# Quaternion attention beside the FFN: 128-row bias matmuls, earlier evacuation, moved product steps, smaller weight pieces

## What was changed

The three one-row matmuls (`ones_row` of 1x128 times a bias or carry row of 1x1024) become matmuls with 128 rows: `row0` has ones in its first row and zeros below, and the bias and carry tiles are 128 rows, zero below the first. The four running sums of a mid pass move from steps 9 to 12 to steps 7 to 10, and each is evacuated by ScalarE right behind the silu of the same step, where it was behind the next step's silu. Ten product steps, not six, run ahead of a mid pass; the second products (`retrieve`) begin at step 11, not 13, and the statistics of their result are taken in steps 20 to 23, not after step 23. The carry is updated after them. The first block's layernorm moves from pass 6 to pass 5, `down(6, 1)` goes behind its keys and values as in other passes, and the bias row of pass 3 is finished after the residual of `down(3, 0)`. Wo, Wk and Wv arrive in 24 pieces of 1024 columns spread over weight pieces 40 to 155, where 12 pieces of 2048 went in fours at 60, 80 and 100; TensorE waits for Wk and Wv at pass 6 only. Two unused constants go.

```diff
           (0, 2, 1), (1, 2, 1), (0, 3, 0), (1, 3, 0), (0, 3, 1), (1, 3, 1)]
-NB0 = 6
+NB0 = 10
...
-                carry_bf = TB("carry_bf", [1, 1024], BF16)
-                bkp = TB("bkp", [1, 1024], BF16)
-                bvp = TB("bvp", [1, 1024], BF16)
-                bias = TB("bias", [1, 1024], BF16)
+
+                carry_bf = TB("carry_bf", [128, 1024], BF16)
+                bkp = TB("bkp", [128, 1024], BF16)
+                bvp = TB("bvp", [128, 1024], BF16)
+                bias = TB("bias", [128, 1024], BF16)
+                row0 = TB("row0", [128, 128], BF16)
...
+                def norm_block(p):
+                    return 0 if p == 5 else p - 6 if 7 <= p <= 13 else None
...
                             if p < 7:
                                 xload("B", 4 * (p + 1) + i)
-                            elif fronts(p):
-                                xload("1", 4 * (p - 6) + i)
+                            elif norm_block(p):
+                                xload("1", 4 * norm_block(p) + i)
                         for i in range(4):
                             rload(p, 0, i)
                         if p < 7:
                             E.wait_ge(gu_ok, 24 * p + 24)
                             for i in range(4):
                                 turn("B", 4 * (p + 1) + i, lnT)
-                        if p == 6:
+                        if p == 5:
                             for i in range(4):
                                 xload("1", i)
...
+                    E.memset(row0[:, :], 0.0).then_inc(one_ok, 1)
+                    E.wait_ge(one_ok, 2)
+                    E.memset(row0[0:1, :], 1.0).then_inc(one_ok, 1)
+                    for r in (bkp, bvp, bias, carry_bf):
+                        E.memset(r[:, :], 0.0).then_inc(one_ok, 1)
...
-                        if m == 40:
-                            E.dma_start(bcol[:, :], dlnb[:, :]).then_inc(cw_ok, 16)
-                            E.dma_start(gcol[:, :], dlng[:, :]).then_inc(cw_ok, 16)
-                            E.dma_start(carry[:, :], dbo[:, :]).then_inc(cw_ok, 16)
-                            E.dma_start(bkp[:, :], dbk[:, :]).then_inc(cw_ok, 16)
-                            E.dma_start(bvp[:, :], dbv[:, :]).then_inc(cw_ok, 16)
-                        if m in (60, 80, 100):
-                            for j in range(4):
-                                s = slice(j * 2048, (j + 1) * 2048)
-                                dst, src = {60: (Wgo, dWo), 80: (Wk, dWk), 100: (Wv, dWv)}[m]
-                                E.dma_start(dst[:, s], src[:, s]).then_inc(cw_ok, 16)
+                        if m == 36:
+                            E.wait_ge(one_ok, 7)
+                            for dst, src in ((bcol, dlnb), (gcol, dlng), (carry, dbo)):
+                                E.dma_start(dst[:, :], src[:, :]).then_inc(cwo_ok, 16)
+                            for dst, src in ((bkp, dbk), (bvp, dbv)):
+                                E.dma_start(dst[0:1, :], src[:, :]).then_inc(cwo_ok, 16)
+                        if m % 5 == 0 and 40 <= m < 160:
+                            j = (m - 40) // 5
+                            dst, src = ((Wgo, dWo), (Wk, dWk), (Wv, dWv))[j // 8]
+                            c = slice(j % 8 * 1024, j % 8 * 1024 + 1024)
+                            E.dma_start(dst[:, c], src[:, c]).then_inc(cwo_ok if j < 8 else cwk_ok, 16)
...
                             if mids(p):
                                 for i in range(NB0 + 3 * hc, min(28, NB0 + 3 * hc + 3)):
                                     bound(b, i)
-                                if fronts(p) and 9 <= hc <= 12:
-                                    xstats("1", 4 * (p - 6) + hc - 9)
-                                if hc >= 13:
-                                    for i in range(3 * (hc - 13), min(28, 3 * (hc - 13) + 3)):
+                                if norm_block(p) and HM <= hc < HM + 4:
+                                    xstats("1", 4 * norm_block(p) + hc - HM)
+                                if hc >= HM + 4:
+                                    for i in range(3 * (hc - HM - 4), min(28, 3 * (hc - HM - 4) + 3)):
                                         retrieve(b, i)
-                                if hc == 23:
-                                    carry_on(b)
+                                if hc >= 20:
+                                    if hc == 20:
+                                        E.wait_ge(qs, 28 * (2 * b + 2))
+                                    t = 4 * b + hc - 20
+                                    stats("r", t, bb[:, t % 4 * 1024:t % 4 * 1024 + 1024])
                         if p < 7:
                             negmean("B", 4 * (p + 1), 4, p + 2)
+                        if mids(p):
+                            negmean("r", 4 * b, 4, b + 1)
+                        if norm_block(p):
+                            negmean("1", 4 * norm_block(p), 4, norm_block(p) + 1)
+                            ones_plus(norm_block(p))
+                        if mids(p):
+                            carry_on(b)
+                        for i in range(4):
+                            residual(p, 0, i)
...
                             E.wait_ge(bias_ok, 3)
                             E.memset(carry[:, :], 0.0).then_inc(bias_ok, 1)
-                            E.memset(carry_bf[:, :], 0.0).then_inc(bias_ok, 1)
-                            E.wait_ge(bias_ok, 5)
-                        if p == 6:
+                            E.wait_ge(bias_ok, 4)
+                        if p == 5:
                             for t in range(4):
                                 xstats("1", t)
-                        if mids(p):
-                            E.wait_ge(qs, 28 * (2 * b + 2))
-                            for t in range(4 * b, 4 * b + 4):
-                                stats("r", t, bb[:, t % 4 * 1024:t % 4 * 1024 + 1024])
-                            negmean("r", 4 * b, 4, b + 1)
-                        if fronts(p):
-                            negmean("1", 4 * (p - 6), 4, p - 5)
-                            E.tensor_scalar(r1p[:, 4 * (p - 6):4 * (p - 5)], rstd["1"][:, 4 * (p - 6):4 * (p - 5)],
-                                            1.0, None, ALU.add).then_inc(r1p_ok, 1)
-                        for i in range(4):
-                            residual(p, 0, i)
+                            negmean("1", 0, 4, 1)
+                            ones_plus(0)
                         if mids(p):
                             for t in range(4 * b, 4 * b + 4):
                                 rest(t)
                                 if t % 4:
                                     negmean("2", t - 1, 1, t)
                             negmean("2", 4 * b + 3, 1, 4 * b + 4)
-                        if p == 6:
-                            for i in range(4):
-                                residual(p, 1, i)
                         if fronts(p):
                             norms(p - 6)
                             unit(p - 6)
                             for i in range(NB0):
                                 bound(p - 6, i)
-                        if p != 6:
-                            for i in range(4):
-                                residual(p, 1, i)
+                        for i in range(4):
+                            residual(p, 1, i)
...
-                            if mids(p) and 10 <= hc <= 13:
-                                t = 4 * b + hc - 10
+                            if mids(p) and HM <= hc < HM + 4:
+                                t = 4 * b + hc - HM
...
-                            i = E.matmul(ps[:, h], ones_row[:, :], bias[0:1, h], start=False, stop=True,
+                            i = E.matmul(ps[:, h], row0[:, :], bias[:, h], start=False, stop=True,
...
-                                i = E.matmul(psX[j][:, h], ones_row[:, :], brow[0:1, h], start=False, stop=True,
+                                i = E.matmul(psX[j][:, h], row0[:, :], brow[:, h], start=False, stop=True,
...
-                            m = E.matmul(psX[0][:, h], ones_row[:, :], carry_bf[0:1, h], start=False, stop=True,
+                            m = E.matmul(psX[0][:, h], row0[:, :], carry_bf[:, h], start=False, stop=True,
...
-                            if mids(p) and 9 <= hc <= 12:
-                                running(4 * b + hc - 9)
-                            if mids(p) and hc == 13:
+                            if mids(p) and HM <= hc < HM + 4:
+                                running(4 * b + hc - HM)
+                            if mids(p) and hc == HM + 4:
...
-                            E.wait_ge(cw_ok, 16 * 17)
+                            E.wait_ge(cwo_ok, 16 * 13)
...
                         if p == 6:
-                            down(p, 1)
-                            E.wait_ge(bias_ok, 5)
+                            E.wait_ge(bias_ok, 4)
                             E.wait_ge(gs_ok, 8)
```

(56 more changed lines are left out.)

## What the kernel has to compute

```python
x = x + attn_a(layernorm(x))    # 8 query heads over one K and V of 128 columns
x = x + ffn(layernorm(x))       # silu(x @ wg.T) * (x @ wu.T) @ wd.T, hidden 3072, int weights / 127
x = x + attn_b(layernorm(x))
x = x + ffn(layernorm(x))       # the same weights again

def attn_b(x):
    keys = (x @ Wk.T + bk).reshape(B, L, 256, 4)
    keys = keys / max(norm(keys, axis=-1), 1e-12)
    values = (x @ Wv.T + bv).reshape(B, L, 256, 4)
    memory = cumsum(quat_mul(values, keys), axis=1)
    r = quat_mul(memory, quat_conj(keys)).reshape(B, L, 1024) / sqrt(positions)
    return (layernorm(r) * ln_g + ln_b) @ Wo.T + bo
```

## Baseline

| | |
|---|---|
| time, median of 3 | 4184.85 us (4165.52 to 4239.76) |
| the profiled execution's own time | 4161.37 us |
| its span (slowest core) | 4159.8 us |
| TensorE busy | 3883.8 us (93%) |
| weight loads / VectorE / ScalarE / GpSimd busy | 1611.6 / 1721.3 / 1735.6 / 401.0 us |
| granted TensorE clock, mean over the cores | 0.974 to 0.980 |
| share of TensorE in the chain that ended last | 51% |

### Its profile

The page is one execution under the profiler, slowest core; times in us unless marked ns, Lnnn a source line. Parts: engine busy times, 40 slices in busy tenths (PEclk is TensorE's granted clock), DMA queues, the critical chain, the costliest instruction groups (busy, mean ns, idle before and its releaser), DMA issues.

```text
span 4159.8 us, 55976 instructions; the slowest of 8 cores (4121.8 to 4159.8 us)
## 1 busy us (share of the span) xinstructions
PE 3883.8 (93%) x18808; PEld 1611.6 (39%) x18808; DVE 1721.3 (41%) x2567; ACT 1735.6 (42%) x1923; POOL 401.0 (10%) x701
## 2 busy tenths in 40 slices
PE   3799999999999879998999989999999999999999
PEld 1333333333333334443444433433333333343434
DVE  4355555555554522222222234453534344454431
ACT  4588888888888711111211212222222121212111
POOL 1100000000000011111111101010000001010111
PEclk8899999999999989999999989999999999999999
DMA  9411212210101157877776744655646464646485
GB/s 226 93 25 38 62 37 67 52 36 32 36 11 36 35 188 224 229 187 201 210 209 195 208 154 142 192 159 163 164 155 182 137 177 147 167 157 157 151 210 155
DMA packets 326467, 562.05 MB, mean 135 GB/s; under 512 B 186672, under 2 KB 186672, under 8 KB 323632
## 3 DMA queue, kind: packets, MB, share of 16 engines
q0 software_dynamic: 88112, 331.93, 28.4%
q1 hardware_dynamic: 238080, 226.54, 20.1%
HBM read 479.22 MB, written 85.98 MB: 136 GB/s over the span
## 4 chain that ended last, share of the span: by engine, by line
PE 51%; DMA 4%; DVE 3%; SPq 3%; ACT 2%; issue 2%; DVEq 0%; ACTq 0%; POOLq 0%
PE psG L1087 16%; PE psU L1087 16%; PE psX L1141 5%; PE psG L1107 5%; PE psU L1107 5%; SPq L739 2%; DMA xb<-x2s 2%; PE psX L1159 1%; PE psX L1144 1%; PE psX L1124 1%; DVE bns L842 1%; DVE bns L843 1%; ACT vals L1044 1%; DMA lnT<-xn 1%; DMA wr<-wgu 1%
## 5 line engine op out<-in xcount | busy, mean ns | idle before, releaser
L435 ACT ACTIVATE PT<-psL,negc 128x1024 bf16<-128x1024 f32 x1024 | 1105.0, 1115 | 175.9 <-PE psL L508 173.4
L1087 PE MATMUL psG<-lnT,wr 128*128 128x512 bf16 x3072 | 742.3, 385 | 66.1 <-DMA lnT<-xn 37.3
L1087 PE MATMUL psU<-lnT,wr 128*128 128x512 bf16 x3072 | 728.1, 380 | 0.0
L1039 ACT ACTIVATE gb<-psG 128x512 bf16<-128x512 f32 x384 | 229.5, 598 | 1153.6 <-PE psU L1087 1153.4
L943 DVE SCALAR_TENSOR_TENSOR hact<-psU,gb 128x512 bf16<-128x512 f32 x384 | 265.6, 692 | 913.9 <-ACT gb L1039 913.9
L508 PE MATMUL psL<-Q_all,K_fm 128*128 128x512 bf16 x2048 | 613.2, 381 | 6.9 <-ACT PT L435 2.6
L523 PE MATMUL psO<-PT,Vt 128*128 128x512 bf16 x2048 | 609.7, 379 | 0.0
L1087 PEld LDWEIGHTS psG<-lnT,wr 128*128 128x128 bf16 x3072 | 300.2, 99 | 442.0 <-issue 98.1
L1087 PEld LDWEIGHTS psU<-lnT,wr 128*128 128x128 bf16 x3072 | 301.7, 98 | 366.5 <-issue 7.2
L1107 PE MATMUL psG<-wr,hact 128*128 128x512 bf16 x1536 | 396.8, 381 | 20.2 <-DVE xr L860 16.7
L1107 PE MATMUL psU<-wr,hact 128*128 128x512 bf16 x1536 | 395.9, 380 | 0.0
(11 more groups left out here) (143 smaller groups left out, 3009.8 us busy)
## 6 DMA issues: line engine op xcount, KB each, us to landing
wr<-wgu POOLq DMA_DIRECT2D x384, 512.0 KB, 4.1
wr<-wd POOLq DMA_DIRECT2D x192, 512.0 KB, 4.3
xa<-x SPq DMA_DIRECT2D x64, 512.0 KB, 5.9
xb<-x2s SPq DMA_DIRECT2D x64, 512.0 KB, 9.2
x1s<-xa SPq DMA_DIRECT2D x32, 512.0 KB, 2.6
xb<-x1s SPq DMA_DIRECT2D x32, 512.0 KB, 9.5
xr<-x1s SPq DMA_DIRECT2D x64, 256.0 KB, 8.3
x2s<-xr SPq DMA_DIRECT2D x64, 256.0 KB, 5.5
```

Source lines behind the costliest of these rows:

```text
L435: E.activation(PT[e % NPT][:, :], psL[e % 2][:, :], AF.Exp, bias=negc[b % 2][:, :], scale=1.0).then_inc(exp_ok, 1)
L1039: E.activation(gb[k % 2][:, :], psG[k % 2][:, :], AF.Silu, bias=0.0, scale=S127).then_inc(silu_ok, 1)
L1087: i = E.matmul(ps[:, :], wr[m % NWR][:, o + c * 128:o + c * 128 + 128], lnT[:, c * 512:(c + 1) * 512], start=(c == 0), stop=(c == 7))
```

## Expected

TensorE was taken to bound stage B, busy 93% of the span. The terms, 48 + 46 + 16 + 15 + 14 + 5 = 144 us, gave 4017 from the profiled 4161 us and 4041 from the median 4185; forecast 4025, between 3985 and 4075.

## Measured

The kernel now needs 4.0% less time.

The change makes the kernel faster: 0.960 of before (95% interval 0.958 to 0.962). Undisturbed times are 3991 to 4000 us, against 4151 to 4185 us.

What follows compares the result with a forecast made beforehand.

Steps and rivals of the forecast that it cites:

- The one-row matmuls: Stage B, 256 one-row matmuls on TensorE's path: each costs about 0.19 us too much; 128 rows save about 48 us.
- The running sums: Three of four sums per block wait for psX[0]'s evacuation, 45.9 us in 24 waits; evacuating sooner saves nearly all.
- The slow steps behind the sums: Behind some gaps eight matmuls take 2.85 us, not 1.9; 2 us for each of eight blocks, 16 us saved.
- The projection: It waits 21.4 us for x3; the statistics preceding it move some 6 us forward, saving 15 us.
- Passes 3 and 6: Residual waits of 16.7 us and late products, about 22 us saved, less some 8 us pass 5 may lose.
- The other side: Late residuals and gate/up products cost eight passes 20 us each, 128 rows save nothing: about 4190 us; slower given 0.02.
- The weight pieces: Smaller weight pieces may give 5 us.

## Review

### Why the prediction was right

The forecast was 4025 us, between 3985 and 4075, and the kernel takes 3991 to 4000 us (4151 to 4185 before): the right way, within the range, 25 to 30 us too high.

**The main cause** is that TensorE, which bounds stage B, lost two kinds of gap around the quaternion layer's small matmuls: 51.6 us of lengthened steps into and out of one-row bias and carry matmuls, and 49.8 us of waiting for one PSUM tile to be evacuated, of the 169 us by which stage B got shorter (means over cores). With those two parts alone in the old kernel it took 0.976 of its time and stage B was 92 us shorter; with either undone in the new one stage B grew by 36 and by 48 us.

**The one-row matmuls** were sized at 48 us from 256 steps of 0.19 us (2.14 less 1.96 is 0.18, or 46 us), if the 128-row form steps like its neighbours. It does: nine matmuls step on in 1.94 us, where they took 2.14, and the trace lost 51.6 us. With 64 rows the steps are as long as with one row (50.9 and 50.5 us over plain steps), so the price is for a row count other than the neighbours', and not for the single row. The Trainium skill, TensorEngine Tiling (Array Packing), says in its section Key Properties that changing the tiling mode drains TensorE, and in its section Available Configurations it lists 64 rows as a mode of its own; if a matmul of 64 rows counts as one in that mode, the 64-row kernel pays too, and the trace agrees that it pays: 0.32 us, not 0.216, from the start of a 64-row matmul to that of the next. That it is a drain, no run here shows. What the prediction left out is that TensorE, now quicker, meets the next wait: TensorE's waits for ScalarE to empty the keys' PSUM tile rose from 4.8 to 12.4 us, and with the one-row form back they are 2.5 us and stage B is 36 us longer, not 50.

**The running sums** were sized at 46 us, by letting the evacuation hide in a gate/up step. With the evacuation alone put back behind the next silu, all 24 waits returned at their old length although the products still ran ahead. So it was ScalarE's program order that held back psX, and not late products.

**The slow steps behind the sums** (over 0.3 us and mostly 0.43, where a plain step takes 0.216) were sized at 16 us and laid to those waits. They did go, but near the sums they were worth 9 us (10.6 to 1.5 over the plain step), and the waits alone do not make them. In the kernel before, 51 to 76 steps of a core near the sums took over 0.3 us; with the waits alone put back into the new kernel there are 16 to 22, with the one-row matmuls alone 16, as many as in the new kernel, where these are the steps into and out of the one-column matmuls. So neither makes them alone. Both together were not put back, so it is not shown that the two suffice without the rest of the kernel before. In all of stage B slow steps fell from 31.3 to 8.1 us; those away from the sums stood behind other gaps that closed.

**The projection** was sized at 15 us, which is what its waits for x3 (VectorE's addition, which empties its PSUM tile) lost: 17.3 to 2.4. With VectorE's old order put back they are 13.3 us again and stage B is 26 us longer. The keys' waits did not rise on this account: with the old order they are 15.0 us too.

**Passes 3 and 6** were to gain 22 us and pass 5 to lose some 8. The waits behind the bias of pass 3 (5.1 us), between the `down` matmuls of pass 6 (9.9) and for the late product behind it (8.9) are gone, 24 us, while pass 5 grew from 124.3 to 139.0 us, all as means over cores: the loss is larger than forecast, by the mechanism that was named, and 9 us are left of the 14 in the sum. These moves were not undone by themselves. SyncE's list in pass 5 of the kernel after, with VectorE's residual behind it:

```profile
2263.85 8.24 SPq L741 DMA_TRANSPOSE xnT<-xn  x4
...
2272.19 2.28 SPq L755 DMA_DIRECT2D x2s<-xr  x4
...
2276.60 4.17 SPq L750 DMA_DIRECT2D xr<-x1s  x4
...
2281.21 0.69 DVE L867 SCALAR_TENSOR_TENSOR xr<-psG,xr 128x512 f32<-128x512 f32 x1 [18.74 <-DMA xr<-x1s]
```

The reload of xr goes out at 2276.6 us only, behind four transposes and four stores, and the residual on which the next pass waits 15.3 us stands behind it.

**The other side**, ten product steps that delay the last residual of each pass and moved statistics that hold back the gate/up products, did not come: the passes that hold both keys and sums last 180 to 187 us after, 193 to 210 before, and no gate/up matmul waits for VectorE between its neighbours any more.

**The weight pieces** are the term that was most mis-sized: 5 us, for which the prediction named no row. With the small pieces bunched as before, stage B is 27 us longer, 26 of them in passes 1 and 2. On its slowest core 7.9 us of that are a wait for a weight; for the larger part the transposes landed after 20.6 us instead of 6.7, the reload of the residual behind them came late, and TensorE then waited 13.8 us for the residual. The kernel before has that wait too, and no term of the prediction held it:

```profile
PE psG L1087 <- DVE xr L860: 13.8, 1, 13.8
```

These 22 us too few are most of what the forecast sum of 144 us lacked of the 169 by which stage B got shorter. That the misses of the other terms nearly cancel is luck: rows and sums gave 7 us more and slow steps away from the sums some 10 that no term held, while slow steps near the sums gave 7 less, passes 3, 5 and 6 gave 5 less, and the keys' waits took 8 back.

### What to carry to other kernels

A small matmul in a stream of full ones is priced from start to start, over its neighbours too: filled up with zeros to the same row count it can be cheaper than the narrow one. Where one PSUM tile is used in turn, look where its evacuation stands in the other engine's list before moving the products. A side load is better spread over the weight stream than sent in a bunch, and its price is looked for in the queues that it delays, not only in waits for itself; and what two closed gaps give in the trace is more than the time gained, until the next wait behind them is moved too.

### What the runs showed of the hardware

A matmul of 64 rows between ones of 128 costs as much as one of a single row: 0.2 us over both its steps. A run of eight one-column matmuls (128 rows) pays only at its ends, 0.1 us each; from the kernel after:

```profile
2487.18 1.89 PE L1096 MATMUL psU<-lnT,wr 128*128 128x512 bf16 x8
2489.00 1.89 PE L1178 MATMUL psX<-bb,ones_col 128*1 128x512 bf16 x8
2490.82 1.90 PE L1096 MATMUL psG<-lnT,wr 128*128 128x512 bf16 x8
```

The eight take 1.82 us from their first start to the next matmul's, 0.09 more than eight plain steps. The slow steps near the sums appeared only where two things met. In the kernel before TensorE's granted clock was 0.65 of full speed, part of the time at its lower level of 1.2 GHz, in these 3 us behind a sum that had waited 1.9 us and carried one-row matmuls (window, us, busy us of each engine with counts, granted clock, DMA share, GB/s):

```profile
2905.00:2908.00 3.00, 3.00 (x10) 1.12 (x10) 0.00 (x0) 0.00 (x0) 0.00 (x0) 0.65 0.00 0
```

In the new kernel, with the same waits and 128-row matmuls the steps near the sums stayed plain on four of six cores and nearly so on the other two, and with one-row matmuls and no waits on all six. Why, and whether the two together are enough, was not settled.
